# Partial sums, roots and a diagonal: three changes to a four-layer graph network kernel

**Profile.** The page is one execution under the profiler, slowest core; times in us unless marked ns, Lnnn a source line. Parts: engine busy times, 40 slices in busy tenths (PEclk is TensorE's granted clock), DMA queues, the critical chain, the costliest instruction groups (busy, mean ns, idle before and its releaser), DMA issues.

```text
span 969.2 us, 12334 instructions
## 1 busy us (share of the span) xinstructions
PE 925.6 (96%) x4838; PEld 469.4 (48%) x4838; DVE 519.6 (54%) x1221; ACT 317.6 (33%) x429; POOL 162.2 (17%) x182
## 2 busy tenths in 40 slices
PE   1789999999998999999999999999999999999996
PEld 1444555555444454555545454545545554554544
DVE  6655555556898767585756345462736350312314
ACT  5777776732543213130312122141313210100101
POOL 1011001023132101010111022121312132121100
PEclk9899999999999999999999999999999999999999
DMA  9999999966766575644362466353641556364411
GB/s 371 365 373 394 369 381 347 357 210 250 282 225 242 195 293 196 239 151 174 124 234 99 138 258 234 139 209 133 222 166 66 173 221 222 122 210 161 155 63 44
DMA packets 64826, 213.40 MB, mean 220 GB/s; under 512 B 4352, under 2 KB 43008, under 8 KB 44288
## 3 DMA queue, kind: packets, MB, share of 16 engines
q1 hardware_dynamic: 55904, 178.53, 50.9%
q0 software_dynamic: 5056, 30.41, 7.7%
q10 hardware_dynamic: 3808, 3.67, 1.1%
HBM read 159.65 MB, written 52.95 MB: 219 GB/s over the span
## 4 chain that ended last, share of the span: by engine, by line
PE 82%; DMA 7%; DVE 6%; ACT 3%; issue 1%; SPq 0%; POOL 0%; DVEq 0%; ACTq 0%
PE bank L801 58%; PE bank L651 14%; PE bank L751 6%; DMA arena<-in_adj 5%; ACT field L874 2%; PE bank L644 1%; PE bank L811 1%; DMA x_between_layers<-arena 1%; DVE arena L1171 1%; DMA field<-s_slabs 1%; PE bank L635 1%; DMA arena<-in_x 0%; DVE arena L1237 0%; PE bank L706 0%; DVE field L1100 0%
## 5 line engine op out<-in xcount | busy, mean ns | idle before, releaser
L801 PE MATMUL bank<-field 128*128 128x512 fp8e4 x2688 | 589.7, 379 | 0.1
L801 PEld LDWEIGHTS bank<-field 128*128 128x128 f16 x2688 | 262.0, 98 | 306.9 <-issue 1.1
L651 PE MATMUL bank<-field 128*128 128x512 fp8e4 x1024 | 232.6, 385 | 0.6 <-DVE pooled_unit L1144 0.6
L651 PEld LDWEIGHTS bank<-field 128*128 128x128 f16 x1024 | 101.7, 99 | 117.0 <-issue 7.6
L1268 DVE TENSOR_TENSOR arena<-bank,arena 128x512 f32<-128x512 f32 x48 | 33.1, 690 | 214.9 <-PE bank L811 97.8
L874 ACT ACTIVATE field<-arena,tiny 128x2048 fp8e4<-128x2048 f32 x64 | 127.9, 1999 | 30.2 <-DMA arena<-in_adj 30.0
L965 ACT ACTIVATE arena<-arena,pooled_unit 128x512 f16<-128x512 f32 x48 | 33.3, 718 | 179.2 <-DVE arena L1268 114.8
L959 ACT COPY arena<-bank 128x512 f32<-128x512 f32 x36 | 20.5, 585 | 212.8 <-PE bank L811 122.9
L925 ACT ACTIVATE arena<-arena,ln_bias,ln_scale 128x256 f32<-128x256 f32 x96 | 49.7, 589 | 67.1 <-DVE ln_bias L1199 67.1
L751 PE MATMUL bank<-slots,arena 128*128 128x256 f16 x576 | 67.0, 273 | 1.7 <-DVE arena L1273 1.7
L1273 DVE SCALAR_TENSOR_TENSOR arena<-arena,pooled_unit 128x512 f16<-128x512 f32 x48 | 35.7, 764 | 60.3 <-ACT arena L965 60.3
(11 more groups left out here) (117 smaller groups left out, 599.5 us busy)
## 6 DMA issues: line engine op xcount, KB each, us to landing
arena<-in_adj SPq DMA_DIRECT2D x64, 1024.0 KB, 7.0
field<-s_slabs SPq DMA_DIRECT2D x60, 1024.0 KB, 4.9
s_slabs<-field POOLq DMA_DIRECT2D x24, 1024.0 KB, 4.8
x_between_layers<-arena SPq DMA_DIRECT2D x24, 512.0 KB, 3.2
arena<-x_between_layers SPq DMA_DIRECT2D x24, 512.0 KB, 5.2
arena<-in_x SPq DMA_DIRECT2D x8, 512.0 KB, 4.9
s_slabs<-field SPq DMA_DIRECT2D x4, 1024.0 KB, 6.6
raw_blocks<-field SPq DMA_DIRECT2D x4, 1024.0 KB, 10.7
```

The costliest lines, as they stand in the source:

```text
L651: done = nc.tensor.matmul(bank_[:, :], g[:, j, s, c * P:(c + 1) * P], columns(ch, j), start=(first and s == 0), stop=(last and s == 1))
L801: done = nc.tensor.matmul(bank[BANK_OF[k]][:, :], t_at(layer, b)[:, T_PLACE[k], q, h, :], rhs[:, CHUNKS[layer - 1][b] * CT + q, :], start= ...
```

**Old kernel.**

- median of three timed runs: 975.77 us (973.96 to 975.96)
- the profiled execution: 971.04 us
- its span in the trace: 969.2 us
- mean granted clock of TensorE: 0.989
- PE busy: 925.6 us (96%)
- DVE busy: 519.6 us (54%)
- ACT busy: 317.6 us (33%)
- POOL busy: 162.2 us (17%)
- stream of rows, first half row to last burst: to about 219 us
- chain of work that ended last: PE 82%, DMA 7%, DVE 6%, ACT 3%

**Computes.**

```python
deg = maximum((adj != 0).sum(-1), 1)
h = maximum(layernorm(x), 0)                     # ahead of every layer
# layer 0: A = adj + I, d = rsqrt(A.sum(1)); R, D = h[:2048] @ wr, h[2048:] @ wd
x = x + leaky_relu((d * A * d) @ concat(R, D) + b0, 0.01)
# layer 1: d = (adj.sum(1) + 1e-8) ** -0.5
x = x + ((d * adj * d) @ h) @ w1.T + b1
# layer 2: A = adj + I, d = A.sum(0) ** -0.5
x = x + tanh(((d * A * d) @ h) @ w2.T + b2)
# layer 3: d = rsqrt(deg); every entry of row i is scaled by d[i] * d[i]
x = x + relu(((d * (adj + I) * d) @ h + h) @ w3 + b3)
```

**Patch.**

**Early sums.** Six new units, EARLY, stand ahead of the ten: 2, 2, 4, 4, 6 and 6 steps on row tiles 0.. of the sums (7, 0), (7, 1), (6, 1), (5, 1), (4, 1), (3, 1). A burst ends when an early unit ends. Their copies stand behind row tile j + 2. The later units of the same sums begin where the early ones ended, and POOL stores them with an accumulating DMA (`accum_op=add`) over the early sum in DRAM. Together 179 steps are done during the stream instead of 169; by the end of row tile 9 it is 42 instead of 25.

**Roots.** DVE's Newton steps go. POOL raises to the power -0.5: `rsqrt_var` for the variances of a pair and `rsqrt_deg` for its degrees, two columns each. `pair_step` is split into `lower_pair`, `norm_pair` and `weigh_pair`, and g is written straight from the product's bank.

**Conversions.** `conv(0, 7)` goes behind `add_update(6)`, `conv(0, 2)` behind `scale(7)`, which is in layer 1. In later steps of layer 1, 7 comes ahead of 2.

**Layer 3's diagonal.** The four `make_diags` and POOL's patches of layer 3 go. While layer 3's T's are made, in layer 2 and the first step of layer 3, DVE multiplies the normalised x of each step, which it has in `g_top` and `g_low`, by deg + 1 (`make_diag_part`), POOL stores these 1 MB parts, and SP loads them in layer 3 (`load_diag_part`). PE then adds them to four of the seven products (2, 6, 7, 3) by four fp32 matmuls of 128 x 128 with the identity. The other products carry no diagonal term.

```diff
+EARLY = ((7, 0, 0, 2), (7, 1, 0, 2), (6, 1, 0, 4), (5, 1, 0, 4), (4, 1, 0, 6), (3, 1, 0, 6))
+UNITS = EARLY + ((3, 0, 0, 8), (4, 0, 0, 10), (5, 0, 0, 12), (6, 0, 0, 14), (7, 0, 2, 16), (7, 1, 2, 16),
+                 (6, 1, 4, 22), (5, 1, 4, 24), (4, 1, 6, 27), (3, 1, 6, 30))
...
+            if u < len(EARLY) and at == UNITS[u][3]:
+                break
...
-                if at == units[u][2] - 1:
-                    copied_behind[min(j + 3, T - 1)].append(u)
+                if at == UNITS[u][3] - 1:
+                    copied_behind[min(j + (2 if u < len(EARLY) else 3), T - 1)].append(u)
...
+            def load_diag_part(i):
+                sp.wait_ge(product_done, 7 * 2 * NC)
+                sp.wait_ge(diag_part_stored[i], 16)
+                sp.dma_start(diag_parts[:, i], diag_dram[i]).then_inc(diag_part_in[i], 16)
...
+            def rsqrt_deg(i):
+                pool.wait_ge(deg_pair_made, i + 1)
+                pool.tensor_tensor(root[:, 0:2], radicand[:, 0:2], power[:, 0:2], ALU.pow).then_inc(deg_root_made, 1)
...
-                    pool.dma_start(partial_dram[u], partial_out[:, u % 2, :]).then_inc(partial_stored[u % 2], 16)
+                    ch, c, first, _ = UNITS[u]
+                    if first > 0:
+                        before = [v for v in range(u) if UNITS[v][:2] == (ch, c)][0]
+                        pool.wait_ge(partial_stored[before % 2], 16 * (before // 2 + 1))
+                        pool.dma_start(partial_dram[ch - STREAMED, c], partial_out[:, u % 2, :], accum_op=ALU.add) \
+                            .then_inc(partial_stored[u % 2], 16)
...
-            spill_made(0, 2, 7)
+            spill_made(0, 7)
             remove_diagonal(7)
             rsqrt(6)
...
-                if ends and layer == 3:
-                    pe.wait_ge(diag_made, i + 1)
+                if ends and layer == 3 and k in DIAG_OF:
+                    pe.wait_ge(diag_part_in[i], 16)
                     for q in range(CT):
...
+                        done = nc.tensor.matmul(bank[BANK_OF[k]][:, q * P:(q + 1) * P], diag_part(i, k)[:, q, :], ident[:, :],
+                                                start=False, stop=(q == CT - 1), skip_group_check=(k == 6))
...
+            def weigh_pair(i):
...
+                V.tensor_scalar(radicand[:, 0:2], radicand[:, 0:2], CODE, 1.0 / CODE, ALU.add, ALU.mult) \
+                    .then_inc(deg_pair_made, 1)
...
+                dve.wait_ge(deg_root_made, i + 1)
...
-            conv(0, 2)
-            conv(0, 7)
             scale(2 * NC - 2)
             t_both(NC - 2)
             fetch_pooled(7)
             add_update(2 * NC - 2)
+            conv(0, 7)
...
+            def make_diag_part(b):
...
+                for to, at in ((g_top, first), (g_low, first + H)):
+                    to = to.rearrange("p q (s m) -> p q s m", s=2)
+                    by = diag_scale[:, :, at:at + CT].rearrange("p s (q a) -> p q s a", a=1).to_broadcast([P, CT, 2, P])
+                    last = V.tensor_tensor(to, to, by, ALU.mult)
+                after(last)
+                after(V.tensor_tensor(g_low[:, :, P:C], g_low[:, :, P:C], g_low[:, :, 0:P], ALU.subtract))
+                V.tensor_tensor(g_low[:, :, P:C], g_low[:, :, P:C], g_top[:, :, P:C], ALU.subtract).then_inc(diag_part_made, 1)
```

277 lines of the change are left out of this document (123 added, 154 removed).

**Predicted.** TensorE, busy 925.6 of 969.2 us, bounds the kernel, so only its idle time and own work count. Hand-over with stream +0.8, diagonal +1.5, removed wait -0.7 make +1.6: 972.6 profiled, 977.3 on the median; range 970.5 to 983.5.

**After the run.** The edit cost 0.53% of the run time.

The changed kernel takes 979.13 us in the median of 20 runs, the kernel before 973.75 in as many: a ratio of 1.0053, with a 95% interval of 1.0044 to 1.0063. So the change costs 5.4 us. The forecast was 977.3, 0.16% above its own reference of 975.77, with chances of 0.38 for slower, 0.37 for no change and 0.25 for faster, and its range of 970.5 to 983.5 held the time. That 979.13 lies so near to 977.3 is in part luck: the reference was 2.0 above the median of the 20 runs, and as a difference +1.6 was forecast where +5.4 came. The profiled execution of the changed kernel took 978.46 us with a span of 976.7, which is 7.5 more than the span of before. In which stage they lie the two traces do not say.

The account below looks back on a forecast made before the run.

Parts of the forecast that it names:

- Latency of a pair: First pairs: with POOL taking the root, pair 0 starts at 22.15 us, 2.1 earlier than before.
- The ring: First pairs: ScalarE's copies of early sums delay the next pair; costs 5.5 us, carries 7.3 us of work forward.
- the way from pair 3 to pair 4: First pairs: 0.5 + 4.05 + 0.5 + 4.05 + 3.7 us behind the sixth copy at 66.0; pair 4 at 78.8.
- the way from pair 4 to pair 5: First pairs: 11.3 us, TensorE busy with pair 4 while loads set the pace; pair 5 at 90.1.
- The rival on the clock: TensorE's clock falls after two waits, in early pairs or at conversion 2: +3.9 us, 981.2; chance 0.14.
- The end of the stream: End of the row loads' stage: 5.5 - 3.0 = 2.5 us later than before.
- The hand-over: Layer 0 to layer 1: moved conversions shift TensorE's waits to conversions 7 and 2; +0.8 us with the stream in it.
- the third round: Hand-over: TensorE's pass over products 4, 3, 7 and 2 needs the T ready at 326.3, starting 0.8 us later.
- Layer 3: Last layer's diagonal: 16 fp32 groups cost 14.0 us where f16 groups cost 12.5, +1.5; the wait at 735.11 goes, -0.7.
- The open ring: First pairs: bursts end before ScalarE wants to copy, pair 5 keeps 84.6; -3.9 us in sum, 971.9 profiled; chance 0.25.
- The stores: First pairs and stream: six accumulating stores hold up rows or land late, losing 3 to 6 us: 982; chance 0.06.
- The fp32 rival: Layer 3's diagonal: fp32 matmuls cost twice what was taken, +14 us more, 991; chance 0.05.

Follow-up runs that it names:

- the third experiment: The changed kernel with layer 1's two moved conversions put back ahead of chunk 7's sums: 979.42 us, 1.0051 of the kernel before.
- the second experiment: The changed kernel with its six early sums copied by VectorE instead of ScalarE: 970.89 us, 0.9969 of the kernel before.

**Why the prediction was right, and where it fell short.**

**Latency of a pair: right.** Forecast 22.15, measured 22.09. The roots alone give 0.39%.

**The ring: right in its mechanism, too small in two terms.** Forecast pair starts 22.15, 37.25, 51.0, 65.65, 78.8 and 90.1; measured 22.09, 36.59, 50.10, 64.48, 79.72 and 93.06. Taking the copies off ScalarE brings pair 5 from 93.06 to 85.14, taking the sums out brings it to 83.06: that the copies close the ring is shown. (Copies by ScalarE further back in its queue were not tried.) The first term that failed is the way from pair 3 to pair 4. The sum had 13.15 for it, with the four half rows converted as soon as ScalarE was free; it took 15.24, since ScalarE waited 2.56 for the last one's load (74.20). Each of the three rounds before had been 0.2 to 0.6 shorter than taken, so that pair 3 came 1.2 early and only 0.9 of the miss is seen at pair 4. The second is the way from pair 4 to pair 5. It was taken at 11.3 us, TensorE's work at full clock, and took 13.34. Two windows of the changed kernel, and one with VectorE's copies that holds its wait of 2.91 at 73.84 (us; busy of PE, PEld, DVE, ACT, POOL; granted clock; DMA share; GB/s):

```profile
78.00:82.00 4.00, 2.27 (x8) 1.39 (x9) 1.63 (x4) 3.65 (x6) 0.00 (x0) 0.50 0.94 330
82.00:86.00 4.00, 4.00 (x16) 1.62 (x15) 2.58 (x8) 2.48 (x4) 1.67 (x3) 0.76 1.01 385
```

```profile
72.00:76.00 4.00, 2.16 (x12) 1.27 (x13) 1.75 (x5) 3.44 (x3) 0.00 (x0) 1.00 0.95 334
```

Behind the wait of 4.65 TensorE ran at 1.2 GHz: 26 matmuls in 7.40 us instead of the 5.78 that 26 take at 93.50, and transposes in 1.11 instead of 0.66, some 2.1 us in all. The rival on the clock had this price, 1.9 for one such fall, but put it at the 2 us waits inside the pairs and at conversion 2. The forecast's own sum implied a wait of some 2.6 us ahead of pair 4 (65.65 and the 10.6 of work that pair 3 takes, to 78.8), and did not list it; it came out at 4.65. The clock fell there in each of the four traces that keep both the copies and the roots, behind waits of 4.65 to 5.41. But the length of the wait alone does not tell whether it falls. Behind a wait of 3.07 at the hand-over the granted clock was 1.00 without the early sums (284.96) and 0.57 with VectorE's copies (284.07). And of the twelve waits of 1.98 inside the pairs of those four traces one was followed by slow matmuls, 12 in 2.74 us instead of 1.48, in the timeline of PE with f16 halves:

```profile
44.03 2.74 PE L665 MATMUL bank<-slots 128*128 128x256 f16 x12 [1.98 <-DVE slots L1058]
```

**The end of the stream.** Forecast +2.5, measured +6.3: the 3.0 of pair 5, and 0.9 in the pair whose burst waited at 109.09 for ScalarE's copy of the sum before it (13.87 us for this pair, 105.17 to 119.04, where one of before took 12.97). In the three other traces with the same first pairs the call stands at 228.21 to 229.89, so that this end moves by some 2 us between executions. Of the forecast's step counts behind pair 5 the difference of seven is right, the numbers are not: the program has 137 steps behind row tile 9, before 144, not 111 and 118.

**The hand-over: its order right, its slack wrong.** The waits came as forecast: the root 3.05 (forecast 2.9), TensorE for conversion 7 0.84 (1.0) and for conversion 2 3.55 (3.6). That the conversions' move is neutral was the sum's own result (-4.5, +4.7 and +0.3), and the third experiment bears it out. But a stream that ended 3.8 later than forecast moved everything behind it by as much; chunk 7's sums ended at 307.3, not 302.3. From chunk 3's sums to the last T VectorE takes 84.9 to 86.9 us (start to start) in twelve of the fourteen traces, in all but the two that deal the steps to chunk 3 first without early sums (91.16 and 88.73). Two smaller terms were missing: an x load that comes 0.9 later (3.32 at 270.45, 2.43 before), and slow matmuls behind the wait of 3.55, so that the third round starts 0.7 behind the T it needs. A last 0.4 lies in the kernel before, whose third round the forecast put at 325.5: counted back from its projection, over 118 matmuls of 0.216, it began at 325.1. Altogether +6.6 at the first projection of layer 1 (357.18 against 350.57), where +0.8 was forecast.

**Layer 3: right.** The group was forecast at 0.87 and took 0.89; from the projection at 740.78 to the last one at 968.41 it is 227.63 us, before 225.89 (735.11 to 961.00): +1.74 where +1.5 was forecast. From the first projection of layer 1 to that at 740.78 it is 383.60 us, before 384.54 (350.57 to 735.11): -0.94, of which the wait is 0.68 (0.7 forecast). The Trainium skill's four passes for a true fp32 product (FP8 and Floating Point Precision, TensorE Precision Notes) agree with these rows: 0.22 for one fp32 matmul against 0.056 for one f16.

**The rivals.** The open ring didn't come in the changed kernel, but the second experiment built it: 0.9969, with the diagonal's 0.8 us in it, close to the 0.9960 forecast for that case (971.9). That the two agree is partly luck: in its trace the stream ends 0.7 earlier, not 3, and the first projection of layer 1 comes 1.4 earlier, where the third round was to come 4.7 earlier. The stores do not explain the slowdown: with all six accumulating stores in place that version is faster than before. A smaller price of theirs is not excluded. What their reading costs by itself (the Trainium skill, DMA: Bandwidth & Descriptors, Rules for kernel authors) no run here shows. The fp32 rival is out. The clock rival is part of what happened: one fall in the first pairs, some 2.1 us, and 0.7 behind conversion 2.

So +6.6 - 0.9 + 1.7, and 0.1 behind the last projection, make the +7.5 in the spans, where +0.8 - 0.7 + 1.5 = +1.6 was forecast; by the medians it is +5.4.

**The two fastest versions.** Roots on GpSimd, the moved conversions and a diagonal in f16 halves, without early sums: 0.9892. With early sums copied by VectorE and the root first: 0.9888. The first is the simpler of two that measure the same.

**What to carry to other kernels.**

Ahead of moving work into an idle engine's time, follow every queue that the result passes through: here the added sums were cheap for TensorE, and their copies tied ScalarE, which feeds the next pair, to TensorE's pace. Cost a wait on TensorE with what can follow it, its first microseconds at half clock, and list all the waits that the sum itself implies. And work saved on an engine that then waits for another is no gain: of the early sums' ten steps, once free of the ring, 1.0 of 4.3 us was left, and the rest ended as waits for VectorE's chain and as slow matmuls behind one of them.
